# Cross-attention: a unit's two row scores issued among its four column scores instead of behind them

### What is the reference?

```python
scores = jnp.einsum('bhqd,bhkd->bhqk', Q, K) / np.sqrt(D_K)
log_w = jnp.log(weights + 1e-20)[:, None, None, :]
attn = jax.nn.softmax(scores + log_w, axis=-1)
out = jnp.einsum('bhqk,bhkd->bhqd', attn, V)
```

### Which lines change?

The four column scores become single products. Where a unit has exactly two row scores and the first is of the array's first half, the order is: column 0 on half 0, column 0 on half 1, row 0 (half 0), column 1 on half 1, row 1 (half 1), column 1 on half 0. The signal to ScalarE comes with the last of them. Other units keep the old order.

```diff
+                def crossed_scores(b, u, first, row_score):
+
+                    columns_wait(b, u, first)
+                    columns_part(u, 0, 0)
+                    columns_part(u, 0, 1)
+                    row_score(0)
+                    columns_part(u, 1, 1)
+                    row_score(1)
+                    columns_part(u, 1, 0).then_inc(scored, 1)
...
-                            if not tail or u == (G - 2) * KT:
-                                scores_columns(b, u, first)
                             jobs = cross_ring(g, kt, first, last)
-                            for kind, a in jobs:
-                                if kind != "scores":
-                                    break
-                                a, ahead = a
+                            rows = [a for kind, a in jobs if kind == "scores"]
+
+                            def row_score(n):
+                                a, ahead = rows[n]
                                 if a == 0:
                                     pe.wait_ge(load_in[(g + ahead) % G],
                                                (b + 1 + (g + ahead) // G) * (16 * NL))
-                                scores_rows(use + k, (start_bank(first) + k) % 3, (g + ahead) % G, a, True)
-                                k += 1
+                                scores_rows(use + k + n, (start_bank(first) + k + n) % 3, (g + ahead) % G, a, True)
+
+                            crossed = len(rows) == 2 and [cross_banks()[a][3] for a, ahead in rows] == [0, 1]
+                            if crossed:
+                                crossed_scores(b, u, first, row_score)
+                            elif not tail or u == (G - 2) * KT:
+                                scores_columns(b, u, first)
+                            if not crossed:
+                                for n in range(len(rows)):
+                                    row_score(n)
+                            k += len(rows)
```

More of the change, by code:

```diff
@@ L1279, in _, with columns_wait @@
                     scores_rows(XA + 1 + a, (XA + 1 + a) % 3, 1, a, True)
-                def scores_columns(b, u, first):
+                def columns_wait(b, u, first):
                     g, kt = divmod(u, KT)
@@ L1287, in scores_columns, with columns_part @@
                         pe.wait_ge(exped, b * UNITS + u - 1)
+                def columns_part(u, j, par):
+                    g, kt = divmod(u, KT)
                     m = P if kt < KT - 1 else LAST
+                    rows = slice(HALF * par, HALF * par + KROWS + MP)
+                    return pe.matmul(S[0:m, u % 2, par, j * T:(j + 1) * T],
+                                     kb[g][rows, j, kt * P:kt * P + m], qb[g][rows, j, :],
+                                     start=True, stop=True)
+                def scores_columns(b, u, first):
+                    columns_wait(b, u, first)
                     for j in range(2):
                         for par in range(2):
[L1291 to L1294, removed]
+                            mm = columns_part(u, j, par)
                     mm.then_inc(scored, 1)
+                def crossed_scores(b, u, first, row_score):
+                    columns_wait(b, u, first)
+                    columns_part(u, 0, 0)
[4 more added lines that the diff above has]
+                    columns_part(u, 1, 0).then_inc(scored, 1)
                 def batch(b, first, last):
```

### What did one profiled run look like?

The page is one execution under the profiler, slowest core; times in us unless marked ns, Lnnn a source line. Parts: engine busy times, 40 slices in busy tenths (PEclk is TensorE's granted clock), DMA queues, the critical chain, the costliest instruction groups (busy, mean ns, idle before and its releaser), DMA issues. The chain is left out here.

```text
span 992.0 us, 22453 instructions
## 1 busy us (share of the span) xinstructions
PE 911.9 (92%) x8720; PEld 453.1 (46%) x8728; DVE 805.9 (81%) x1740; ACT 585.3 (59%) x681; POOL 190.7 (19%) x289
## 2 busy tenths in 40 slices
PE   1848999999789999999999999999999997999998
PEld 1434555565323333333333333333333325888887
DVE  7964777776789999999999999999999914655554
ACT  2414444444126777878878878788788795322221
POOL 8547344445410000000000000000000003200000
PEclk9979999999759999999999999999999996999999
DMA  5371877778674242424242424242424000000000
GB/s 166 117 206 24 242 227 260 253 246 277 146 218 134 42 82 42 83 42 82 43 81 43 82 43 81 43 81 44 77 47 80 4 3 1 1 13 1 11 11 11
DMA packets 60281, 91.37 MB, mean 92 GB/s; under 512 B 8864, under 2 KB 45216, under 8 KB 59800
## 3 DMA queue, kind: packets, MB, share of 16 engines
q1 hardware_dynamic: 60184, 90.04, 35.9%
HBM read 50.46 MB, written 37.98 MB: 89 GB/s over the span
## 5 line engine op out<-in xcount | busy, mean ns | idle before, releaser
L1365 ACT ACTIVATE x_probs<-S 128x1024 f32<-128x1024 f32 (+1 forms) x416 | 423.8, 1026 | 136.2 <-PE S L1292 124.4
L1405 DVE TENSOR_REDUCE x_pmax<-ring 128x1 f32<-128x512 f32 x768 | 476.8, 681 | 15.7 <-PE ring L1235 14.4
L1264 PE MATMUL U<-x_probs,x_v 128*9 128x256 f32 (+1 forms) x3328 | 259.2, 383 | 2.6 <-ACT x_u L1356 0.4
L1235 PE MATMUL ring<-x_k,x_q 51*128 51x512 bf16 x768 | 204.0, 395 | 12.3 <-DVE x_pmax L1405 9.9
L1292 PE MATMUL S<-x_q,x_k 54*128 54x256 bf16 (+1 forms) x1664 | 165.4, 276 | 0.6 <-ACT x_probs L1365 0.4
L1292 PEld LDWEIGHTS S<-x_q,x_k 54*128 54x128 bf16 (+1 forms) x1664 | 48.9, 96 | 160.6 <-issue 114.1
L948 ACT ACTIVATE s_probs<-S 128x1024 f32<-128x1024 f32 x64 | 51.7, 811 | 83.6 <-PE S L878 82.5
L1379 POOL TENSOR_TENSOR x_mparts<-x_nmax,x_zero 128x8 bf16<-128x8 f32 x32 | 6.4, 200 | 491.2 <-DVE x_nmax L1415 491.2
L1235 PEld LDWEIGHTS ring<-x_k,x_q 51*128 51x128 bf16 x768 | 64.0, 94 | 78.3 <-DVE x_pmax L1405 54.5
L1636 ACT ACTIVATE e_silu<-S 128x512 f32<-128x512 f32 x64 | 38.3, 598 | 100.7 <-PE S L1571 100.7
L1264 PEld LDWEIGHTS U<-x_probs,x_v 128*9 128x9 f32 (+1 forms) x3328 | 50.3, 88 | 102.3 <-issue 76.3
(11 more groups left out here) (185 smaller groups left out, 954.7 us busy)
## 6 DMA issues: line engine op xcount, KB each, us to landing
scr_ks<-c_k SPq DMA_DIRECT2D x48, 400.2 KB, 7.4
x_k<-scr_ks SPq DMA_DIRECT2D x64, 300.2 KB
scr_v<-c_v SPq DMA_DIRECT2D x8, 936.0 KB, 8.9
x_v<-scr_v SPq DMA_DIRECT2D x32, 234.0 KB, 4.8
c_ctx<-in_ctxT SPq DMA_DIRECT2D x8, 800.5 KB, 6.4
e_wd<-scr_ks_self SPq DMA_DIRECT2D x8, 384.0 KB, 4.5
scr_qs<-xn SPq DMA_DIRECT2D x48, 64.0 KB, 3.2
x_q<-scr_qs SPq DMA_DIRECT2D x64, 48.0 KB
```

The lines of the kernel that those rows point to most:

```text
L1235: pe.matmul(ring[r][:], qb[g][rows, j, qt * P:(qt + 1) * P], kb[g][rows, j, RW * c:RW * (c + 1)], start=True, stop=True)\
L1264: mm = pe.matmul(U[32 * t:32 * t + VW, 0:T], vv[g][0:m, kt, t, :], probs[0:m, (g * KT + kt) % 4, par, j * T:(j + 1) * T], start=(kt == 0), ...
L1365: act.activation(probs[0:m, u % 4, :, :], S[0:m, u % 2, :, :], ACT.Exp)\
L1405: dve.tensor_reduce(pmax[i][:, par, TT * j + qt, c:c + 1], ring[r][:], AX.X, ALU.max).then_inc(drained, 1)
```

### How long did it take before?

| | |
|---|---|
| median of three executions | 993.56 us (993.33 to 994.91) |
| profiled execution, its span | 993.78 us, 992.0 us |
| TensorE (PE) busy | 911.9 us, 92% |
| VectorE (DVE) busy | 805.9 us, 81% |
| ScalarE (ACT) busy | 585.3 us, 59% |

### Did it help?

New time over old: 1.005, so close to no change.

The kernel took 998.16 us (997.48 to 1000.06, five runs) against 993.33 us for the kernel before (five runs): 1.005 times, interval 1.0034 to 1.0066, so 4.8 us slower. The profiled execution has a span of 996.6 us.

The account below looks back on a forecast made before the run. VectorE was taken to bound the kernel, TensorE mattering only where VectorE starves. A gain of 0.12 us in each of 26 groups made 3.1 us, from 993.6 to 990.5 us, range 985 to 997.

Parts of the forecast that it names:

- VectorE sets the pace: In the changed stretch VectorE bounds the kernel: row maxima fill 180.4 of 200 us, waiting for TensorE only 5.4 us.
- two gaps: Two places in a group of about 16.35 us where VectorE starves for row scores: 0.25 us and 0.21 us.
- The early first row score shrinks a gap by 0.11 us: First row score behind two column scores instead of four: each of VectorE's two waits can shrink by up to 0.11 us.
- first gap: VectorE's wait of 0.25 us before the row maximum at 610.75; it could shrink by up to 0.11 us.
- second gap: VectorE's wait of 0.21 us before the row maximum at 612.92; forecast to keep most of its size.
- TensorE's six products still take 0.54 us: From a unit's first column score to its values, TensorE's time stays near 0.54 us; each half streams the same columns.
- The price: Last column score stands behind the second row score, which may wait for a ring bank; values held about 0.1 us.
- The hold: Value products that began at 610.64 wait about 0.1 us for the previous unit's exponential, ending near 610.6.
- The strongest way to the other side: Late exponentials hold values, then row scores; VectorE starves 0.3 us more a group, 8 us, 1001 us; slower: chance 0.22.

### Why was the prediction wrong?

**The main cause.** The change delays the signal that all column scores of a unit are done, and with it ScalarE's exponential: it starts 0.68 us behind the unit's first column score instead of 0.44. VectorE, which sets the pace, then starves for row scores in two places of each group of 13 units (0 to 12). One is unit 0, whose exponential stands ahead of the evacuation, ScalarE's copy of the value accumulator: the delay runs through exponential, evacuation and value products to the next row scores, and seven reductions to row maxima take 4.45 us instead of 4.27. The other is the run of units 11, 12 and 0, in which TensorE has no idle time before the change: value products that wait for a late exponential stretch one of these units from 1.09 to 1.22 us, and VectorE's gap before the end of the group is 0.35 us instead of 0.21. The kernel before with only the exponentials of the reordered units delayed, and nothing moved on TensorE, took 1007.78 us against 994.2. With the exponential of unit 0 alone delayed it took 998.76 us, about as much loss as the change (998.16 against 993.33). The changed kernel with the signal put ahead of the second row score took 993.7 us against 993.51.

**VectorE sets the pace: right in the main.** Its work stayed at 806 us and its row maximum at 681 ns; the lost time is its waiting for row scores. But between its two gaps TensorE sets the pace, and there the sum of the prediction counted a gain twice.

**The early first row score shrinks a gap by 0.11 us: right at the first gap, and no gain in time.** VectorE's stretch with the first gap became 0.10 us shorter, and the one from the reciprocal to the end of the twelve reductions 0.09 us. The stretch with the second gap grew by 0.14 us and the seven reductions by 0.18. The prediction gained 0.12 us for each of 26 groups: 0.11 at the first gap, 0.01 at the second, nothing elsewhere. It should have been about 0.12 us lost in an ordinary group (16.47 against 16.35 us), or 0.42 us in a batch of four. Over six and a half batches that is 2.7 us of the 4.8. The profile puts 3.3 us into the whole stretch; 0.9 us precedes every line that the change touches and lies within the scatter between executions, and the remaining 0.4 us stands behind the last row maxima and was not traced. The ratio's interval alone is over 3 us wide.

**TensorE's six products still take 0.54 us: right.** In the changed kernel a unit whose values don't wait has 601.27 us for its first column score and 601.81 for its values. That mixing rows and columns slows the array is not needed to explain anything: the kernel at 993.7 us mixes them too, and the kernels with late exponentials lose time with nothing mixed. The Trainium skill says in "TensorEngine Tiling (Array Packing)", under Key Properties, that different tiles can execute weight loads and products in parallel. The trace agrees: with the signal put ahead of the second row score, that row score began on one half at 611.30 while the row score of 611.19, 0.38 us long, was on the other.

**The price: the step that failed.** The prediction held the second row score's wait for its ring bank (0.5 us in unit 10) to be what delays an exponential. It took 0.1 us of held values from that one unit, let the second gap keep its size, and put the rest of the group at nothing. The hold itself came true in size: the values of unit 10 start 0.67 us behind the next unit's columns instead of 0.54. What it leads to was wrong in three ways.

First, the delay is there in every unit, without any bank wait. The last column score shares its half of the array with the first row score, which has twice its columns, and starts 0.34 us behind the first. The prediction had said that each half streams the same columns, and did not ask when the last *column* score ends. So with the old order in unit 10 alone the same hold came one unit later, and the kernel still took 997.32 us against 993.51, its group 16.47 us.

Second, the second gap did not keep its size: 0.35 us instead of 0.21. The prediction let the 0.11 us of the early row score pay there for the hold, but the 0.10 us that VectorE had gained at the first gap only made it arrive sooner at a row score that came no sooner. From VectorE's copy of the maxima to the reduction behind the second gap pass 3.86 us instead of 3.82, where the prediction had 0.12 us less.

Third, it stopped short of unit 0, two units on, where the evacuation stands behind the exponential: 0.18 us, put at nothing. With the old order there alone the kernel took 995.72 us, and 0.27 of the batch's 0.42 us came back.

**The strongest way to the other side named the mechanism.** It said that late exponentials hold the values and then the row scores, and priced it at 0.3 us a group; the net loss was 0.12 us. The two stretches that grew add up to 0.32 us, and the two with the early row scores gave 0.19 us back. The fault was to give this case 22 chances in 100, when the trace of the kernel before already showed a tight place: in the kernel before, the values of unit 0 start 1.87 us behind its column scores, with exponential and evacuation back to back between them.

**What stays open.** Moving the signal ahead of the second row score gives back all 0.42 us of a batch. The exponential there starts at 0.65 us against 0.68, though the last column score starts at 0.34 us in both; what makes the 0.03 us was not found. It comes back at both places of the group (16.47 to 16.40 us). The largest part, 0.19 us, comes back in the group with the output projection (17.49 to 17.30 us). There the second row score of unit 4 waits for its bank, the exponential starts 0.86 us behind the columns instead of 0.65, and the values start 0.67 us behind the next unit's columns instead of 0.54: here the wait for a bank, the prediction's own mechanism, is seen to hold values. That it makes the whole 0.19 us was not tested.

### What carries over to other kernels?

An order of issue has two products: when each result is ready, and when the *signal* goes out. If one consumer sets the pace (here VectorE) and another has slack on average (ScalarE, 81% busy in the stretch), look for the unit in which the second does extra work before giving a buffer back: its slack is least there, and a delay of 0.28 us in one unit of thirteen cost 0.5% of the kernel. And where two waits of the pacing engine hang on one chain of another engine, a gain at the first is not a second gain at the other. When products are interleaved, place the one that carries a signal so that neither another engine's buffer nor a longer product on the same part of the array stands before it.

### What did the runs show of the hardware?

A product on a free row half of the array started ahead of one issued before it on a busy half. In the kernel with the last column score issued ahead of the second row score, the trace has the row score, on the free half, at 611.30, and the column score, on the half that is busy with the first row score, at 611.41. The exponential started at 611.72, 0.31 us behind that column score; before the change, too, it started about 0.3 us behind the last column score.
